# A four-layer network in one launch: the third layer's normalisations by blocks in a ring, with their variances from rounded squares

### What does this kernel compute?

```python
xn = layernorm(x)                                   # no scale, no bias
# branch 1, retention
sig = sigmoid(xn @ W_ret + b_ret)
ret = scan(lambda c, s: 0.5 * s + 0.5 * c, sig)     # along the tokens
h   = layernorm(xn + ret) * s1 + c1                 # "n1"
out = layernorm(h + gelu(h @ W1 + b1) @ W2 + b2) * s2 + c2   # "n2", W1 256x1024
# branch 2, binary: signs from booleans k0, k1, k2
g = s0 * (concat([xn, -xn]) @ sign(k0))             # 512 -> 1024
g = s1 * ((2 * relu(g)) @ sign(k1))                 # 1024 -> 1024
g = s2 * ((2 * relu(g)) @ sign(k2))                 # 1024 -> 256
x = x + out + g
```

### What was edited?

The full-size `xn` becomes a buffer of each layer; in the third layer it holds a ring of three blocks. Only blocks 0 and 1 are normalised ahead of the interleaved part; block n + 2 is normalised inside it, at the end of retention block n. In this layer the variance is no longer formed in 4 columns: ScalarE writes the squares twice, rounded to fp32r and in float32, VectorE takes the difference, and four fp32r matmuls of 512 columns against a broadcast column of 1/256 sum both, which gives the variance on every partition. The root, the reciprocal and the product follow on 128x512, and the spreading matmuls go. The retention branch now yields 27 times a block by a table of slots (before: 16 times), the binary branch is 4 of its own slots late with weight 2.05 (before: 1.35), and it yields 13 times a block as before. The signs of k1 and k2 are formed inside the interleaved part, in block 0. The boolean bytes get a place of their own beneath later buffers, and the loads are waited for one by one. The other layers keep their normalisation.

```diff
             dve.memset(epsc[:, :], EPS)
-            dve.memset(onec[:, :], 1.0).then_inc(*K.dve.tick("ones"))
+            dve.memset(onec[:, :], 1.0).then_inc(*K.dve.tick("ones0"))
+            dve.wait_ge(*K.dve.has("ones0"))
...
-            Wr = sb("rW", [128, 2, 256])
-            W1 = sb("rW1", [128, 2, 1024])
+            xn = sb("xn2", [128, 2, 3 * BW])
+            W1, Wr = sb("rW1", [128, 2, 1024]), sb("rW", [128, 2, 256])
+            sqh, sql = (sb(f"rsq{n_}", [128, 2, BW], F32R) for n_ in "hl")
             W2 = sb("rW2", [128, 8, 256])
             vec = sb("vec2", [128, 32])
...
-            bh = [sb(f"bh{i}", [128, 2, BW]) for i in range(2)]
+            bh = sb("bh", [128, 2, BW])
...
+            ph2 = ExitStack()
+            sb2 = alloc(ph2)
+            sb2("under", [128, 32 * 1024], U8)
+            raw = sb2("raw", [128, 8, 1024], U8)
+            ph2.close()
             f1 = sb("f1", [128, 2, 8, BW], F32R)
...
-            raw = eh[:, :, :].rearrange("p a b -> p (a b)").bitcast(U8).rearrange("p (a b) -> p a b", a=8)
+            sqr = sqh[:, :, :], fa[:, 3:5, :], sql[:, :, :]
+            sqs = [sqr, (f1[:, 1, 0:2, :], fa[:, 0:2, :], f1[:, 1, 2:4, :])]
...
-            W2R, WK0, WK1, WK2 = load("w2r"), load("w2k0"), load("w2k1"), load("w2k2")
+            W2R, W2U, W2D, WK0, WK1, WK2 = (load(f"w2{n_}") for n_ in ("r", "u", "d", "k0", "k1", "k2"))
...
-            pe_all, dve_all, act_all = norm_all(LN, psr, [bh[0][:, :, :], bh[1][:, :, :], fa[:, 0:2, :], fa[:, 2:4, :]],
-                                                lambda n: [])
...
+            def xr(k, n):
+                return xn[:, k, n % 3 * BW:(n % 3 + 1) * BW]
...
+            AT = dict(mu1=1, var1=3, f=8, mu2=19, var2=22, mul=22, varl=26, dmu1=1, rest1=2, sc1=4, y=17, dmu2=19, rest2=19, sc2=22, dmul=23, restl=24, scl=27, sq1=1, root1=3, sq2=19, root2=22, sql=24, rootl=26)
+            SLOTS, LATE, BINARY = 27, 4, 2.05
...
+            def pe_mean(pe, S, key, src, ready):
+                p = psr.fill(*key, "mu")
+                pe.wait_ge(*K.dve.has("ones"))
+                pe.wait_all(ready)
+                pe.wait_all(psr.freed(*key, "mu"))
+                chain(pe, p[:, :], [(onesm[:, :], src[:, k, :]) for k in range(2)]).then_inc(*S.pe.tick(*key, "mu"))
+
+            def pe_var(pe, S, key, sq):
+                p = psr.fill(*key, "var")
+                pe.wait_ge(*S.dve.has(*key, "rest"))
+                pe.wait_all(psr.freed(*key, "var"))
+                chain(pe, p[:, :], [(onesr[:, 0:1].broadcast_to([128, 128]), t_[:, k, :]) for t_ in (sq[0], sq[2]) for k in range(2)]).then_inc(
+                    *S.pe.tick(*key, "var"))
+
...
+            def dve_rest(dve, S, key, sq):
+                dve.wait_ge(*S.act.has(*key, "sq"))
+                dve.tensor_tensor(sq[2], sq[1], sq[0].bitcast(F32), ALU.subtract).then_inc(*S.dve.tick(*key, "rest"))
+
+            def dve_scale(dve, S, key, xa_, sq):
+                rs = sq[1][:, 0, :]
+                dve.wait_ge(*S.act.has(*key, "var"))
+                dve.reciprocal(rs, rs).then_inc(*S.dve.tick(*key, "rstd"))
+                dve.wait_ge(*S.dve.has(*key, "rstd"))
+                dve.tensor_tensor(xa_, xa_, sq[1][:, 0:1, :].broadcast_to([128, 2, BW]), ALU.mult).then_inc(*S.dve.tick(*key, "bc"))
+
+            def act_squares(act, S, key, xa_, sq, free):
+                act.wait_all(free)
+                act.wait_ge(*S.dve.has(*key, "mu"))
+                act.activation(sq[0], xa_, ACT.Square)
+                act.activation(sq[1], xa_, ACT.Square).then_inc(*S.act.tick(*key, "sq"))
+
+            def act_root(act, S, key, sq):
+                act.wait_ge(*S.pe.has(*key, "var"))
+                act.activation(sq[1][:, 0, :], psr.tile(*key, "var")[:, :], ACT.Sqrt, bias=epsc[:, 0:1]).then_inc(
+                    *psr.emptied(S.act, *key, "var"))
...
             def sp(sp):
+                sp.dma_start(Wr[:, :, :], d["rWr"]).then_inc(*W2R.tick("rWr"))
+                sp.dma_start(vec[:, :], d["vec2"]).then_inc(*W2R.tick("vec2"))
                 sp.dma_start(raw[:, 0:4, :], d["k0"]).then_inc(*WK0.tick("k0"))
-                for t_, n_ in ((Wr, "rWr"), (W1, "rW1"), (W2, "rW2")):
-                    sp.dma_start(t_[:, :, :], d[n_]).then_inc(*W2R.tick(n_))
-                sp.dma_start(vec[:, :], d["vec2"]).then_inc(*W2R.tick("vec2"))
+                sp.dma_start(W1[:, :, :], d["rW1"]).then_inc(*W2U.tick("rW1"))
+                sp.dma_start(W2[:, :, :], d["rW2"]).then_inc(*W2D.tick("rW2"))
                 sp.wait_ge(*SG.dve.has("K0", 1, 1))
                 sp.dma_start(raw[:, :, :], d["k1"]).then_inc(*WK1.tick("k1"))
...
+            def dve_signs1(dve):
                 dve.wait_ge(*WK1.total())
...
+                        chain(pe, p[:, :], [(Wr[:, k, ms], xr(k, n)) for k in range(2)]).then_inc(*RT.pe.tick("sig", n, m))
+                    yield from at.to(AT["mu1"])
+                    pe_mean(pe, RT, ("n1", n), e_, [RT.dve.has("e", n, 1)])
+                    yield from at.to(AT["var1"])
+                    pe_var(pe, RT, ("n1", n), sqr)
                     for m in range(9):
+                        yield from at.to(AT["f"] + m)
                         if m < 8:
+                            ms = slice(m * 128, (m + 1) * 128)
                             p = psr.fill("f", n, m)
...
+                    yield from at.to(AT["mu2"])
+                    pe_mean(pe, RT, ("n2", n), e_, [RT.dve.has("y", n, 1)])
+                    yield from at.to(AT["var2"])
+                    pe_var(pe, RT, ("n2", n), sqr)
+                    if n + 2 < NB:
+                        yield from at.to(AT["mul"])
+                        pe_mean(pe, LN, (n + 2,), both(xT, n + 2), [])
+                        yield from at.to(AT["varl"])
+                        pe_var(pe, LN, (n + 2,), sqr)
+                    yield from at.to(SLOTS)
...
-                weave((pe_reten(pe), 1.0), (pe_binary(pe), 1.35))
+                for n in range(2):
+                    pe_mean(pe, LN, (n,), both(xT, n), [])
+                for n in range(2):
+                    pe_var(pe, LN, (n,), sqs[n])
+                weave((pe_reten(pe), 1.0), (late(pe_binary(pe), LATE), BINARY))
...
+                    yield from at.to(AT["dmu1"])
+                    dve_mean(dve, RT, ("n1", n), e_, bh[:, :, :], [RT.dve.has("e", n, 1)])
+                    yield from at.to(AT["rest1"])
+                    dve_rest(dve, RT, ("n1", n), sqr)
+                    yield from at.to(AT["sc1"])
+                    dve_scale(dve, RT, ("n1", n), bh[:, :, :], sqr)
...
-                    yield
+                    if n + 2 < NB:
+                        yield from at.to(AT["dmul"])
+                        dve_mean(dve, LN, (n + 2,), both(xT, n + 2), xr2(n + 2), [RT.dve.has("e", n - 1, 1), BN.pool.has("xa", n - 1)])
+                        yield from at.to(AT["restl"])
+                        dve_rest(dve, LN, (n + 2,), sqr)
+                        yield from at.to(AT["scl"])
+                        dve_scale(dve, LN, (n + 2,), xr2(n + 2), sqr)
+                    yield from at.to(SLOTS)
...
+                    if n == 0:
+                        dve_signs1(dve)
+                        dve_signs2(dve)
...
-                dve_all(dve, dve_signs(dve))
-                dve.wait_ge(*W2R.total())
+                for n in range(2):
+                    dve_mean(dve, LN, (n,), both(xT, n), xr2(n), [])
+                dve_rest(dve, LN, (0,), sqs[0])
+                dve_scale(dve, LN, (0,), xr2(0), sqs[0])
+                dve_split(dve, 0)
+                dve_rest(dve, LN, (1,), sqs[1])
+                dve_signs0(dve)
+                dve_scale(dve, LN, (1,), xr2(1), sqs[1])
...
+                    yield from at.to(AT["sq1"])
+                    act_squares(act, RT, ("n1", n), bh[:, :, :], sqr, [LN.dve.has(min(n + 1, NB - 1) if n else 0, "bc"), RT.dve.has("n2", n - 1, "bc")])
+                    yield from at.to(AT["root1"])
+                    act_root(act, RT, ("n1", n), sqr)
```

More of the change, by code:

```diff
@@ L207, in build @@
         onesm = sb("onesm", [128, 128])
+        onesr = sb("onesr", [128, 1], F32R)
         epsc = sb("epsc", [128, 1])
@@ L329, in in_turn, with norm_all @@
                 pass
-        def norm_all(S, ps, sqs, ready):
+        def norm_all(S, ps, sqs, ready, xn):
             def pe_all(pe, beside=None):
@@ L363, in layer0 @@
             sb = alloc(ph)
+            xn = sb("xn0", [128, 2, T])
             Wq, Wk = sb("Wq", [128, 2, 256]), sb("Wk", [128, 2, 256])
@@ L434, in layer0 @@
             pe_all, dve_all, act_all = norm_all(LN, psf, [t_[:, i:i + 2, :] for t_ in (QK, ob) for i in (0, 2)],
[L435 removed]
+                                                lambda n: [XIN[n].has("x")], xn)
             names = ("ln0", "gla", "moe")
@@ L1043, in layer1 @@
             sb = alloc(ph)
+            xn = sb("xn1", [128, 2, T])
             GA, GB = sb("gathA", [128, 8, 768]), sb("gathB", [128, 8, 768])
```

(123 more changed lines are left out.)

16 lines of the change are left out of this document (4 added, 12 removed).

### What did one profiled run look like?

One profiled execution on the slowest core, in us unless ns is written; L12 is line 12 of the kernel. 1 busy time (PEld: TensorE's weight loads), 2 busy tenths in 40 slices (PEclk: granted clock), 3 DMA queues, 4 the chain that ended last, 5 costly groups with the idle time before them and its releaser, 6 DMA issues.

```text
span 4325.4 us, 49805 instructions
## 1 busy us (share of the span) xinstructions
PE 3792.1 (88%) x18324; PEld 2183.5 (50%) x18324; DVE 2485.5 (57%) x6035; ACT 1702.2 (39%) x3167; POOL 1079.2 (25%) x1141
## 2 busy tenths in 40 slices
PE   8389999767888788888788999999899999999997
PEld 6267777434444444444445566655654444444442
DVE  4134333344787788888864223222467777777781
ACT  3133333222333333333332222222224666656677
POOL 1501111121354455444441222222111010100101
PEclk7699999877989999999988999999899999999999
DMA  4335555012464556555550000000000000000000
GB/s 155 119 107 195 196 199 199 25 37 86 123 194 154 160 180 203 176 174 184 175 172 14 0 1 1 1 1 0 20 1 1 1 1 1 11 11 1 1 1 20
DMA packets 96164, 356.76 MB, mean 82 GB/s; under 512 B 15440, under 2 KB 42720, under 8 KB 85936
## 3 DMA queue, kind: packets, MB, share of 16 engines
q0 software_dynamic: 57328, 301.90, 21.5%
q1 hardware_dynamic: 37504, 49.58, 3.4%
q10 hardware_dynamic: 1088, 2.10, 0.1%
HBM read 322.32 MB, written 31.20 MB: 82 GB/s over the span
## 4 chain that ended last, share of the span: by engine, by line
PE 64%; DVE 23%; ACT 8%; issue 3%; another core or an unknown queue 2%; POOL 0%; DMA 0%; DVEq 0%; SPq 0%; ACTq 0%; POOLq 0%
PE ps L171 49%; PE ps L2073 5%; DVE pm L2257 4%; DVE gathB L1410 3%; PE ps L1666 2%; PE ps L1229 2%; DVE hacc L1394 2%; DVE mi L1352 2%; DVE tm L1282 2%; PE ps L1707 1%; ACT P L2404 1%; DVE mx L1348 1%; DVE gathA L1379 1%; PE ps L536 1%
## 5 line engine op out<-in xcount | busy, mean ns | idle before, releaser
L2257 DVE TENSOR_REDUCE pm<-ps 128x1 f32<-128x512 f32 (+3 forms) x1280 | 693.7, 602 | 148.2 <-PE ps L171 143.3
L2404 ACT ACTIVATE P<-ps 128x512 f32<-128x512 f32 (+3 forms) x1280 | 588.7, 548 | 215.0 <-PE ps L171 213.3
L1537 POOL DMA_INDIRECT gathB<-in_tab,idx x256 | 288.1, 1125 | 498.4 <-PE ps L1229 428.4
L2452 POOL TENSOR_SCALAR_AFFINE_SELECT P<-P 128x256 f32<-128x256 f32 x256 | 103.7, 408 | 918.7 <-ACT P L2404 914.2
L1537 POOL DMA_INDIRECT gathA<-in_tab,idx x256 | 269.7, 1054 | 196.0 <-DVE gte L1366 118.3
L171 PE MATMUL ps<-KS,QS 64*128 64x512 f32 (+3 forms) x1280 | 301.5, 423 | 17.7 <-DVE pm L2257 4.0
L2073 PE MATMUL ps<-P,Va 128*32 128x512 f32 (+3 forms) x2560 | 300.0, 541 | 11.5 <-POOL P L2452 6.1
L171 PE MATMUL ps<-QS,KS 64*128 64x512 f32 (+3 forms) x1280 | 284.9, 421 | 7.4 <-DVE xT L2210 4.4
L171 PE MATMUL ps<-f,K 128*128 128x512 f32 x1024 | 262.2, 409 | 7.4 <-POOL f L1854 5.4
L171 PEld LDWEIGHTS ps<-KS,QS 64*128 64x128 f32 x1280 | 138.3, 184 | 240.1 <-DVE pm L2257 86.2
L171 PE MATMUL ps<-WS,xn 128*128 128x512 f32 x512 | 232.7, 598 | 0.0
(11 more groups left out here) (366 smaller groups left out, 7201.7 us busy)
## 6 DMA issues: line engine op xcount, KB each, us to landing
xs_sorted<-zero SPq DMA_DIRECT2D x1, 9088.0 KB, 33.8
xs<-xs_sorted SPq DMA_DIRECT2D x71, 128.0 KB
ys_sorted<-ys SPq DMA_DIRECT2D x71, 128.0 KB
gathA<-in_tab,idx POOLq DMA_INDIRECT x256
gathB<-in_tab,idx POOLq DMA_INDIRECT x256
out<-xT SPq DMA_DIRECT2D x8, 512.0 KB, 3.1
xT<-in_x SPq DMA_DIRECT2D x4, 512.0 KB, 9.0
xT<-in_x ACTq DMA_DIRECT2D x4, 512.0 KB, 8.4
```

The costliest lines, as they stand in the source:

```text
L1537: pool.indirect_dma_start(out=(GA, GB)[half][:, h, :], out_offset=None, in_=d[f"tab{half}"], in_offset=bass.IndirectOffsetOnAxis(ap=idx[t ...
L2257: dve.tensor_reduce(pm[:, 2 * pr + hh, qt, c:c + 1], psx.tile("s", j, pr, qt, c, hh)[:, 0:w], AX.X, ALU.max).then_inc(*psx.emptied(PP.dve, ...
L2404: act.activation(P_[:, hh, off:BW], psx.tile("s2", j, n, kt, pr, hh)[:, off:BW], ACT.Exp).then_inc(*psx.emptied(MN.act, "s2", j, n, kt, pr ...
L2452: pool.affine_select(out=P_, in_=P_, compare_op=ALU.is_ge, fill=0.0, base=0, pattern=[[0, 2], [1, 128]], channel_multiplier=-1).then_inc(* ...
```

### How fast was the old version?

| | |
|---|---|
| time, median of 3 | 4333.07 us (4330.66 to 4335.81) |
| profiled execution, its own time | 4327.17 us |
| its span in the trace | 4325.4 us |
| mean granted TensorE clock | 0.93 of full speed |
| busy, share of the span | TensorE 88%, VectorE 57%, ScalarE 39%, GpSimd 25% |
| chain that ended last | TensorE 64%, VectorE 23%, ScalarE 8%, issue 3% |

### What was expected?

The prediction took TensorE to set the time, busy 93.56 of 100 us. Its terms, -30 + 14 - 34 + 18 - 31 = -63 us, gave 4270 us; it leaned to 4267 us, range 4225 to 4305.

### Faster or slower?

About level: a run takes 0.33% more time than it did.

The kernel after takes 4341.5 us (4333.4 to 4350.7, 13 runs), the kernel before in the same comparison 4326.5 us: ratio 1.0033, 95% interval 1.0024 to 1.0042. It is slower by 14 us; the forecast had 4267 us against 4333, 66 us less.

A forecast was written before the change was run, and what follows sets the result against it.

The forecast's parts named there:

- earlier start: Start of the third layer: waiting for two normalised blocks only, through a longer chain, starts the branches about 30 us earlier.
- work that comes ahead of it: Block 0: retention head without the binary branch beside it, and signs of k1 before the first large binary chains, +14 us.
- matmuls saved: Variance and spreading on TensorE, third layer: sixteen norms save 2.1 us each, -34 us.
- input norms moved inside: Interleaved part of the third layer: six input norms move in, mean 2.1 us and variance 1.0 us each, +18 us.
- idle time: TensorE's idle time, near 45 us over the layer: two thirds go through more slots and fewer waits, -31 us.
- VectorE's share: VectorE's difference and wide reciprocal in the norms: taken to matter only where TensorE waits, given no term in the sum.
- the longer chain of a normalisation: Each norm: subtraction, two squares, difference, root with table load, wide reciprocal and product, about 8.5 us by estimate.
- They matter only where TensorE waits for them: Third layer: second square, difference, wide root and reciprocal count only where TensorE, busy 93.56 of 100 us, waits.
- their terms in the forecast: Third layer, order of work: start -30, work ahead of large binary chains +14, input norms inside +18, idle time -31 us.
- The counterargument in the forecast: Inner norms: half the longer chain exposed in all 22 puts 94 us where 14 were left, about 4347 us.
- Slower: Whole kernel: slower by over 0.2%, chance 0.05, against 0.92 for faster and 0.03 for within 0.2%.

### Why was the prediction wrong?

**Main cause.** The new variance takes its reciprocal on 128x512 instead of 128x4. VectorE needs 3.35 us for it instead of 0.18, 24 times in the layer, 80.4 us in all. With these reciprocals replaced by a product with 1.0 (0.52 us in the mean; the inverse is left out) and nothing else changed, the kernel ran at 0.9913 of the kernel before instead of 1.0033: 52 us, more than the whole loss of 14 us. Everything else that the change does, with that product in place, is a gain of 38 us.

**The step that failed.** The forecast added up 30 us for an earlier start, -14 for work that comes ahead of it, 34 for matmuls saved, -18 for input norms moved inside and 31 for idle time, and left VectorE's share out, because its wider operations would matter only where TensorE waits for them. That term, put at nothing, measured 52 us. Behind it stands a price. The prediction gave the longer chain of a normalisation about 8.5 us. Its other links (subtraction 1.2, squares 2.1, difference 1.2, table load and root 2.0, product 1.2) make 7.7 already, so under 1 us was left for the wide reciprocal; it measured 3.35, and the links 11.1. The forecast called the 8.5 us an estimate but named no row for the reciprocal. Two rows of the kernel before, over its whole span (busy us, mean ns), would have given one:

```profile
L288 DVE RECIPROCAL rstd<-rstd 128x4 f32<-128x4 f32 x56 | 9.9, 177 | 72.6 <-ACT rstd L311 72.2
L763 DVE RECIPROCAL w<-w 128x32 f32<-128x32 f32 x1 | 0.4, 353 | 0.0
```

The second belongs to another layer. From 4 to 32 elements a partition the time grows by 176 ns, 6.3 ns an element; carried on to 512 that is 3.4 us.

**"They matter only where TensorE waits for them".** True, but read too narrowly. VectorE is busy only 41 us in 100 after the change, and yet it held TensorE back, because its instructions run in order: a reciprocal in front of a scan or a difference delays that too. With the reciprocals kept on VectorE but taken off the normalisations' own chains, the kernel stood at 1.0002, so of the 52 us some 39 come from the engine's time and some 13 from the later result. The intervals of the ratios leave the 13 us open by 7 and the 39 by 13, and VectorE had 10 us of products more in that kernel. The traced boundary between two blocks of the kernel after (start us, us, instruction, idle before) shows such a delay:

```profile
2389.34 0.43 DVE L1884 CAST f<-fa 128x512 fp32r<-128x512 f32 x1 [7.97 <-ACT fa L1954]
2389.69 3.35 DVE L1651 RECIPROCAL fa<-fa 128x512 f32<-128x512 f32 x1
2391.62 1.26 ACT L1917 ACTIVATE reh<-ps,vec 128x512 f32<-128x512 f32 x2
2393.07 1.22 DVE L1653 TENSOR_TENSOR xn<-xn,fa 128x1024 f32<-128x1024 f32 x1
2394.21 1.28 DVE L1811 TENSOR_TENSOR_SCAN reh<-half,rl,reh 128x512 f32<-128x512 f32 x1
...
2397.82 0.69 DVE L1818 SCALAR_TENSOR_TENSOR reh<-reh,xn 128x512 f32<-128x512 f32 x1
```

and TensorE in the same stretch:

```profile
2398.56 3.49 PE L171 MATMUL ps<-reh,onesm 128*128 128x512 f32 x4 [6.60 <-DVE reh L1818]
```

ScalarE had the first scan's input ready at 2392.3, halfway through its two instructions. But the input norm's reciprocal and product end at 2394.3, only then do the next block's scans run, and TensorE stands for 6.60 us. About 1.9 us of these are the delay: from the matmuls that feed the scans to the first scan it is 5.84 us here and 3.98 at the same boundary without the reciprocals. The rest of the wait is the scans and sums themselves.

**The start: 30 us earlier, less 14 us for work ahead of the first large matmuls.** The mechanism was right. The first scan runs 51.3 us after the layer's start before the change and 21.7 us in the kernel without the reciprocals, 30 us earlier. The first block's binary result is added 158.8 us after the layer's start before the change and 144.1 us without the reciprocals: -15 against a forecast of -16 for both terms together; the 14 us alone were not measured. With the reciprocals the first scan runs at 27.6 us, but the result is added at 159.9 us: by then the lead is used up.

**The work: 34 us of matmuls saved, 18 us for input norms moved inside.** The sign was right, the saving too large. Variance and spreading took TensorE 76.8 us for the layer's 24 norms before and 38.8 after, 1.6 us a norm where 2.1 had been forecast, since the four fp32r matmuls took 1.6 us and not 1.0. TensorE's busy time in the layer fell by 43.0 us.

**The idle time: -31 us.** Wrong by itself. I had two thirds of 45 us vanish because the norms got more slots. With the old variance in the new order, TensorE's waits are 55.0 us against 59.6 before the change, so the order removed 5 us. With the whole change they are 113.1 us, and without the reciprocals 70.8. One wait per norm less was bought with a second square, a difference and wider operations on the two engines between the matmuls. Moving the first norm's slots apart, in the kernel after, brought nothing (8 us slower, within the noise) and only moved the wait from the branch's sum (36.6 to 19.6 us) to the scaled result (21.7 to 40.0 us).

**The two halves apart.** The ring, the early start and the slots with the old variance gave 0.9959, 18 us faster; their terms in the forecast made 29. The new variance alone in the old order gave 1.0218, 95 us slower. In the new order the same variance costs 32 us (from -18 to +14) where the forecast had it save 34, and without the reciprocals it gives 20 (from -18 to -38). The counterargument in the forecast, half of an 8.5 us chain exposed in 22 norms, had 4347 us, 14 above the 4333 of before, and 14 above the kernel before is what was measured. It had the idle time grow by 49 us, and the waits grew by 53.5; but its chain was too short by the same reciprocal, and most of the cost came from VectorE's time and not from the chain, so that the totals meet is partly luck. Slower got 5% of the chances, too little where a link of the chain had no row beside it.

**Open.** Which of VectorE's pieces behind the inner reciprocals pass the delay on was not isolated; leaving out the 16 inner ones gave 37 us though the largest wait, that for the branch's sum, stayed (37.6 us).

### What carries over to other kernels?

Before a narrow result is made wide to save a spreading step, look up every operation that widens with it: one costly operation (here the reciprocal, 0.18 to 3.35 us) can outweigh all the matmuls that go. Look for it in the whole profile and not in the layer alone: two sizes give a price by the element. If there is none, this price is the widest part of the range. An engine that is busy 40% and runs in order still costs time with every long instruction that stands in front of something TensorE waits for.

### What did the runs show of the hardware?

VectorE's reciprocal took 177 ns for four float32 a partition, 353 ns for 32 and 3351 ns for 512: 6.2 to 6.3 ns for each further element. A float32 product of two tensors with 1024 a partition takes 1225 ns, 1.2 ns an element; the product with a constant at 128x512 took 0.42 us at the least, an eighth of the reciprocal.

The Trainium skill, "VectorE: DVE Perf Modes", section "First, the fixed hardware budget", says that the reciprocal is an iterative divide with a repeat count of 8. The trace agrees in that an element costs it several times what it costs a product; no run here shows the count itself, and the page gives no duration.

The product of two tensors is not always that fast. In the kernel without the reciprocals 6 of the 24 scaling products took 2.17 us (1402 and 1580 ns in the mean of the two groups), in the kernel after all took 1.22. One of the six, with GpSimd's work at that time:

```profile
2401.24 0.42 DVE L1651 TENSOR_SCALAR fa<-fa 128x512 f32<-128x512 f32 x1
2401.40 1.38 POOL L1985 TENSOR_TENSOR f<-fa,f 128x512 fp32r<-128x512 f32 x1 [5.53 <-DVE f L1884]
2401.70 2.17 DVE L1653 TENSOR_TENSOR xn<-xn,fa 128x1024 f32<-128x1024 f32 x1
```

All six start 0.29 us behind the start of such a subtraction on GpSimd and run 1.09 us beside it; none of the other 18 overlaps any work of GpSimd, and in the kernel after, where the reciprocal stands between the cast and the product, none of the 24 does. That the overlap delays the product is read from this coincidence and was not tested by itself. The replacement therefore freed 2.6 us a norm (3.351 + 1.225 against 0.520 + 1.458), 62 us in all, of which 52 came out in the time.

More waiting went along with a lower granted TensorE clock. The same 2304 matmul records of the layer took 704.9 us at a mean of 0.95 with 70.8 us of waits, 713.2 us at 0.94 with 113.1 us, and 740.5 us at 0.91 with 167.8 us (the new variance in the old order).
